# Router LayerNorm and router-weight copies moved from VectorE to ScalarE, with a new order of work on all engines

**Trace summary.** One profiled execution on the slowest core, in us unless ns is written; L12 is line 12 of the kernel. 1 busy time (PEld: TensorE's weight loads), 2 busy tenths in 40 slices (PEclk: granted clock), 3 DMA queues, 4 the chain that ended last, 5 costly groups with the idle time before them and its releaser, 6 DMA issues.

```text
span 3555.3 us, 56415 instructions
## 1 busy us (share of the span) xinstructions
PE 3160.4 (89%) x19904; PEld 1829.3 (51%) x19904; DVE 3162.4 (89%) x4573; ACT 2080.6 (59%) x3729; POOL 1752.6 (49%) x996
## 2 busy tenths in 40 slices
PE   3589999999999999999999999999999999989787
PEld 1155555555555555555555555555555555555555
DVE  2899999999999999999999999999999999999872
ACT  2556656655656665665665665665565666565542
POOL 1544555555455555455554455555545555555530
PEclk8698988898888898898989898889888889899786
DMA  4523444422434432344432344442344442244400
GB/s 128 139 78 75 113 100 116 108 77 76 109 96 116 112 83 78 98 101 111 116 97 80 77 108 104 116 107 74 79 110 96 116 112 80 78 100 99 95 4 7
DMA packets 206961, 335.10 MB, mean 94 GB/s; under 512 B 35836, under 2 KB 185436, under 8 KB 202588
## 3 DMA queue, kind: packets, MB, share of 16 engines
q1 hardware_dynamic: 202928, 329.17, 36.7%
q10 hardware_dynamic: 3756, 2.33, 0.2%
HBM read 268.38 MB, written 62.99 MB: 93 GB/s over the span
## 4 chain that ended last, share of the span: by engine, by line
PE 54%; DVE 29%; issue 9%; ACT 6%; DMA 1%; POOL 1%; SPq 0%; ACTq 0%; DVEq 0%; POOLq 0%
DVE u L857 14%; DVE u L850 6%; DVE mpad L982 5%; PE PS L1142 5%; PE PS L1040 5%; PE PS L1153 5%; PE PS L1145 4%; PE PS L1143 4%; PE PS L1084 4%; PE PS L1096 4%; PE PS L1189 3%; PE PS L1067 2%; PE PS L1171 2%; PE PS L1068 2%; PE PS L1074 2%
## 5 line engine op out<-in xcount | busy, mean ns | idle before, releaser
L554 POOL TENSOR_TENSOR u<-dtxr,Bb 128x788 f32<-128x788 f32 x768 | 1319.9, 1722 | 1424.7 <-DVE u L850 1179.5
L857 DVE TENSOR_TENSOR_SCAN u<-PS,u 128x394 f32<-128x394 f32 x1536 | 1445.5, 963 | 132.7 <-ACT PS L640 119.5
L640 ACT ACTIVATE PS<-dtr,negA 128x392 f32<-128x392 f32 x1536 | 901.1, 590 | 492.5 <-DVE u L857 478.8
L850 DVE TENSOR_TENSOR u<-u,Cb 128x788 f32<-128x788 f32 x768 | 866.0, 1128 | 1.1 <-DMA Cb<-scr 1.1
L1040 PE MATMUL PS<-u,sumR 128*32 128x394 f32 x3072 | 398.0, 595 | 52.3 <-DVE u L850 50.2
L982 DVE TENSOR_REDUCE mpad<-PS 99x4 f32<-99x788 f32 x384 | 364.6, 971 | 57.6 <-PE PS L1153 53.6
L1153 PE MATMUL PS<-kh,q 32*99 32x197 f32 x3072 | 309.6, 364 | 85.3 <-DVE mpad L982 63.7
L769 ACT ACTIVATE region<-PS 99x788 f32<-99x788 f32 x384 | 310.0, 830 | 119.8 <-PE PS L1171 118.6
L1153 PEld LDWEIGHTS PS<-kh,q 32*99 32x99 f32 x3072 | 212.9, 169 | 243.7 <-DVE mpad L982 86.3
L1171 PE MATMUL PS<-q,kh 32*99 32x197 f32 x3072 | 274.1, 357 | 30.2 <-ACT region L769 25.9
L1171 PEld LDWEIGHTS PS<-q,kh 32*99 32x99 f32 x3072 | 189.4, 166 | 127.9 <-ACT region L769 86.8
(11 more groups left out here) (132 smaller groups left out, 4529.3 us busy)
## 6 DMA issues: line engine op xcount, KB each, us to landing
dtr<-dts SPq DMA_DIRECT2D x384, 197.0 KB, 4.6
dtxr<-dxs SPq DMA_DIRECT2D x384, 197.0 KB, 5.2
region<-in_x_dram SPq DMA_DIRECT2D x32, 1176.0 KB, 5.2
Bb<-scr SPq DMA_DIRECT2D x512, 49.2 KB, 4.4
Cb<-scr SPq DMA_DIRECT2D x512, 49.2 KB, 4.5
dts<-dt SPq DMA_DIRECT2D x32, 591.0 KB, 3.0
dxs<-dtx SPq DMA_DIRECT2D x32, 591.0 KB, 3.6
hdump<-hT SPq DMA_DIRECT2D x32, 394.0 KB, 5.7
```

The lines of the kernel that those rows point to most:

```text
L554: TT(u[k % NU][:], dtxr[:, g:g + 2, :], Bb[:, m:m + 1, :].to_broadcast([128, 2, T]), ALU.mult).then_inc(input_term, u_done.step(k))
L640: A(images(PS[:, EB + i, 0:T])[:, :, 1:], images(dtr[:, SR * c + h + i, :])[:, :, 1:], ACT.Exp, scale=negA[:, c, h + i, m:m + 1]).then_inc ...
L850: TT(u[k % NU][:], u[k % NU][:], Cb[:, m:m + 1, :].to_broadcast([128, 2, T]), ALU.mult).then_inc(c_applied, hc_done.step(k))
L857: V.tensor_tensor_scan(u[k % NU][:, i, :], PS[:, EB + i, 0:T], u[k % NU][:, i, :], 0.0, ALU.mult, ALU.add).then_inc(scanned, h_done.step(( ...
```

**Starting point.**

| what | value |
|---|---|
| time, median of three runs | 3559.35 us |
| time of the profiled execution | 3557.15 us |
| span of its trace | 3555.3 us |
| TensorE busy | 3160.4 us, 89% |
| VectorE busy | 3162.4 us, 89%, 4573 instructions |
| ScalarE busy | 2080.6 us, 59% |
| GpSimd busy | 1752.6 us, 49% |
| mean granted clock of TensorE | 0.876 of full speed |
| chain that ended last | TensorE 54%, VectorE 29%, issue 9%, ScalarE 6% |

**Computes.**

```python
h = patches @ W.T + b; h = concat([cls, h]) + pos_embed          # 64 x 197 x 192

def mamba(x):
    xs, z = split(x @ w_in.T)
    xs = silu(depthwise_conv4(xs))
    delta_raw, bp, cp = split(xs @ w_xproj.T)                     # 1, 16, 16
    delta = softplus(delta_raw @ w_dt.T + b_dt)
    def step(h, dt, bt, ct, xt):
        h = exp(dt[:, :, None] * -exp(a_log)) * h + dt[:, :, None] * bt[:, None, :] * xt[:, :, None]
        return h, einsum('bn,bdn->bd', ct, h) + d_param * xt
    return (scan(step) * silu(z)) @ w_out.T

def ffn(x):                                                       # x is the router's LayerNorm output
    probs = softmax(x @ W_gate.T + b_gate)                        # 8 experts
    w, idx = top_k(probs, 2)
    dispatch = scatter(w, idx)                                    # t x 8
    a_down = einsum('td,nrd->tnr', x, A)                          # 8 experts x rank 16
    sparse = einsum('tno,tn->to', einsum('tnr,nor->tno', a_down, B_lora) * 2, dispatch)
    q, k, v = heads(x @ W_qkv.T + b_qkv + sparse)                 # 12 heads of 16
    return (softmax(q @ k.T * 0.25) @ v) @ W_proj.T + b_proj

h = layernorm(h + mamba(h))          # the router's LayerNorm
h = layernorm(h + ffn(h))
```

**Change tried.** Two pieces of the router's chain go from VectorE to ScalarE, and all four tables are written anew.

- `norm`: instead of VectorE's `(x - mean) * rs`, ScalarE computes `x * rs + (-mean * rs)` within `dev`. For that it first makes the negated means (`nm`) and four columns `-mean * rs` (`mr0` to `mr3`); then come the four tiles (`norm0` to `norm3`).
- `wr`: VectorE multiplied the router's weights by the reciprocal of their sum (`gp`) and copied each weight to 16 columns (`gwr`). Now ScalarE does both in four instructions, one per tile.
- The tables place the pieces of work at other steps. On TensorE, step 4 had six entries and now has three, and `q`, `k` and `v` come in another order. On VectorE, `conv2` follows `stats1`, and `conv1` moves from step 8 to 6.6. Score halves of one unit stand more often beside one another.

```diff
@@ -101,31 +101,32 @@
 STAGE = {"e": 2, "f": 1, "s": 0, "a": -1, "z": -2}
 
 PE_PLAN = {
-    0: ["f xz1"], 1: ["f xz2", "a out0"], 2: ["a out1"], 3: ["f xz3"],
-    4: ["f xz4", "a h1T", "a gate", "f xz5", "z proj0", "z proj1"], 6: ["a spread"], 7: ["a k0", "a q0"],
-    8: ["a v0", "a q1"], 9: ["f bc", "a k2"], 10: ["a s0", "a k1", "a s2", "a s1"],
-    12: ["a s4", "a s3", "a s5", "a s6", "a q2"], 13: ["a s7", "a s8", "e patch0", "a s9", "a v1"],
-    14: ["e patch1", "a s10", "a s11"], 15: ["a m", "a t0", "a t1"], 16: ["e xz0", "a t2", "a t3", "a pv0"],
-    17: ["a t4"], 18: ["a t5", "a pv1", "a t6", "a t7"], 19: ["a pv2", "a t8", "a t9"],
-    20: ["a pv3", "a t10", "a t11"], 21: ["a pv4", "a pv5"], 23: ["a r"],
+    1: ["f xz1", "a out0", "f xz2"], 2: ["a out1", "f xz3", "f xz4"], 3: ["a h1T", "a gate"],
+    4: ["z proj0", "f xz5", "z proj1"], 5: ["a spread", "a q0", "a q1"], 7: ["f bc"], 8: ["a q2"],
+    9: ["a k0", "a k1"], 10: ["a s0", "a k2", "a v0", "a s2"], 11: ["a s1"], 12: ["a s4"],
+    13: ["a s5", "a s6", "e patch0"], 14: ["a s3", "a s8"], 15: ["a s9", "a v1"],
+    16: ["a s7", "e patch1", "a s10", "e xz0", "a s11"], 17: ["a m", "a t2"],
+    18: ["a t1", "a t0", "a t3", "a pv0", "a t4", "a t5", "a pv1"], 19: ["a t6", "a t7"],
+    20: ["a pv2", "a t8", "a t9", "a pv3"], 21: ["a t10", "a t11"], 22: ["a pv4"], 23: ["a pv5", "a r"],
 }
 ACT_PLAN = {
-    0: ["f xz1"], 1: ["f xz2"], 3: ["a dev"], 3.5: ["f xz3"], 4: ["a h1T"], 4.5: ["f xz4"], 5.5: ["f xz5"],
-    6: ["a gate"], 7: ["a k0"], 7.5: ["f silu"], 8: ["z dev"], 8.5: ["a q1", "a q0"], 9: ["f bc"],
-    9.5: ["a k2"], 10: ["z fin", "a v0"], 10.5: ["a k1"], 11.5: ["f abs"], 12: ["f ep", "f square", "f relu"],
-    12.5: ["a q2"], 13.5: ["f lp", "f large"], 14: ["a v1"], 15.5: ["a e0", "a e1"], 16: ["e xz0", "a e2"],
-    16.5: ["a e3"], 17: ["a o0", "a e4", "a e5"], 18: ["a o1", "a e6", "a e7"], 18.5: ["a o2"], 19: ["a e8"],
-    19.5: ["a e9"], 20: ["a o3", "a e10"], 21: ["a e11", "a o4"], 22: ["a o5"], 23: ["a r"],
+    0: ["f xz1"], 2.5: ["f xz2"], 3: ["f xz3"], 3.5: ["a dev"], 4: ["a h1T"], 5: ["a gate", "f xz4"],
+    5.5: ["f xz5"], 6: ["a wr"], 6.5: ["f silu"], 7: ["z dev", "a q0"], 7.5: ["f bc"], 8.5: ["a q2"],
+    9.5: ["z fin"], 10: ["a k0", "a k1", "a q1"], 12: ["a k2"], 12.5: ["a v0"], 13: ["f abs", "f ep"],
+    13.5: ["f square"], 15.5: ["f lp"], 16: ["f large"], 16.5: ["f relu", "a v1"], 17.5: ["a e2", "a e1"],
+    18: ["a e0", "e xz0", "a e3"], 18.5: ["a o0", "a e4"], 19: ["a e5"], 19.5: ["a o1"],
+    20: ["a e6", "a e7", "a o2"], 20.5: ["a e8"], 21: ["a e9"], 21.5: ["a o3"], 22: ["a e10", "a e11", "a o4"],
+    22.5: ["a o5"], 23.5: ["a r"],
 }
 DVE_PLAN = {
-    1.3: ["a yz2"], 3.3: ["a stats0"], 4: ["a stats1"], 4.3: ["a norm"], 5: ["f conv2"], 5.6: ["a gate1"],
-    6.3: ["a gate2"], 7.3: ["a aw", "z res"], 8: ["f conv1"], 9: ["z stats"], 9.6: ["s yz0"], 11: ["a max0"],
-    11.3: ["a max2"], 11.6: ["a max1"], 12.3: ["a max3", "a max4", "a max5"], 13.3: ["a max6"],
-    13.6: ["a max7", "a max8"], 14.3: ["f chosen", "e hT0"], 15.3: ["a max9"], 15.6: ["a max10", "a max11"],
-    16: ["e hT1", "a m"], 18: ["s yz1", "e conv0"],
+    1: ["a yz2"], 2: ["a stats0"], 4: ["a stats1"], 4.3: ["f conv2"], 6: ["a gate1"], 6.3: ["a gate2"],
+    6.6: ["f conv1", "z res"], 7: ["a aw"], 7.3: ["z stats"], 10.6: ["s yz0"], 12: ["a max0"],
+    13.3: ["a max2"], 13.6: ["a max1", "a max4"], 15.3: ["a max5", "e hT0", "a max6"], 15.6: ["a max3"],
+    16: ["a max8"], 16.3: ["a max9"], 16.6: ["f chosen"], 17.3: ["e hT1", "a max7"], 17.6: ["a max10"],
+    18: ["a max11", "a m", "s yz1"], 20: ["e conv0"],
 }
 POOL_PLAN = {
-    3: ["z on"], 9: ["z shift"], 12: ["f series", "f small"], 13: ["f dt", "f dtx"],
+    0: ["z on"], 7: ["z shift"], 14: ["f series", "f small"], 16: ["f dt", "f dtx"],
 }
 
 
@@ -204,6 +205,8 @@
         mv = [sb(f"mv{k}", [ROWS, NTILE, 2]) for k in range(2)]
         rs = [sb(f"rs{k}", [ROWS, NTILE]) for k in range(2)]
         shift = sb("shift", [ROWS, NTILE])
+        nmean = sb("nmean", [ROWS, NTILE])
+        mshift = sb("mshift", [ROWS, NTILE])
         h1 = [sb(f"h1_{b}", [ROWS, NTILE, H1W]) for b in range(2)]
         hcat = sb("hcat", [128, 3, T])
         h1T = [hcat[:, 0, :], hcat[:, 1, :]]
@@ -306,24 +309,23 @@
         z_dve = Order(["res0", "res1"] + [f"ft{t}" for t in range(NTILE)] + [f"fv{t}" for t in range(NTILE)])
         attn_act = sem("attn_act")
         a_act = Order(v for g, w in plan_order(ACT_PLAN) if g == "a" for v in
-                      {"dev": ["ln0", "ln1"], "h1T": ["h1T0", "h1T1"],
-                       "gate": ["ge", "down"], "v0": ["v0", "v1"], "v1": ["v2", "v3"],
+                      {"dev": ["nm", "ln0", "ln1"] + [f"mr{t}" for t in range(NTILE)] + [f"norm{t}" for t in range(NTILE)], "h1T": ["h1T0", "h1T1"],
+                       "gate": ["ge", "down"], "v0": ["v0", "v1"], "v1": ["v2", "v3"], "wr": [f"wr{t}" for t in range(NTILE)],
                        "r": [f"lr{j}" for j in range(HC)] + ["er"]}.get(w, [w]))
         attn_dve = sem("attn_dve")
         a_dve = Order(v for g, w in plan_order(DVE_PLAN) if g == "a" for v in
                       {"stats0": ["st0", "st1"], "stats1": ["st2", "st3"] + [f"mv{t}" for t in range(NTILE)],
                        "gate1": ["gmx", "gd"],
                        "gate2": ["gc0", "gt0", "go0", "gx", "gm1", "ge1", "gc1", "gt1", "go1",
-                                 "gu", "gs", "gw", "gr", "gp", "gwr"],
-                       "norm": [f"norm{t}" for t in range(NTILE)],
+                                 "gu", "gs", "gw", "gr"],
                        "m": [f"qm{j}" for j in range(HC)]}.get(w, [w]) if w[:2] != "yz")
 
 
         READ = {"e_dve": (embed_dve, e_dve), "e_act": (embed_act, e_act), "f_act": (front_act, f_act),
                 "a_act": (attn_act, a_act), "a_dve": (attn_dve, a_dve), "z_dve": (end_dve, z_dve)}
         emptied_by = {"patch0": ("e_dve", "hT0"), "patch1": ("e_dve", "hT1"), "xz0": ("e_act", "tap0"),
-                      "bc": ("f_act", "bc"), "out0": ("a_dve", "norm1"),
-                      "out1": ("a_dve", "norm3"), "proj0": ("z_dve", "res0"), "proj1": ("z_dve", "res1"),
+                      "bc": ("f_act", "bc"), "out0": ("a_act", "norm1"),
+                      "out1": ("a_act", "norm3"), "proj0": ("z_dve", "res0"), "proj1": ("z_dve", "res1"),
                       "h1T0": ("a_act", "h1T0"), "h1T1": ("a_act", "h1T1"), "gate": ("a_dve", "gd"),
                       "down": ("a_act", "down"), "spread": ("a_dve", "aw"), "v0": ("a_act", "v1"), "v1": ("a_act", "v3")}
         for m in range(1, 2 * DC):
@@ -728,9 +730,19 @@
             def attn(a, what):
                 if what == "dev":
                     act.wait_ge(attn_dve, a_dve.count(a, f"mv{NTILE - 1}"))
+                    A(nmean[:], mv[0][:, :, 0], ACT.Copy, scale=-1.0).then_inc(attn_act, a_act.step("nm"))
                     A(rs[0][:], mv[0][:, :, 1], ACT.Ln, bias=eps_sb[:]).then_inc(attn_act, a_act.step("ln0"))
                     act.wait_ge(attn_act, a_act.count(a, "ln0"))
                     A(rs[0][:], rs[0][:], ACT.Exp, scale=-0.5).then_inc(attn_act, a_act.step("ln1"))
+                    act.wait_ge(attn_act, a_act.count(a, "ln1"))
+                    for t in range(NTILE):
+                        A(mshift[:, t:t + 1], nmean[:, t:t + 1], ACT.Copy,
+                          scale=rs[0][:, t:t + 1]).then_inc(attn_act, a_act.step(f"mr{t}"))
+                    act.wait_ge(attn_act, a_act.count(a, f"mr{NTILE - 1}"))
+                    for t in range(NTILE):
+                        A(h1[a.parity][:, t, 0:EMB], PS[0:ROWS, bank(f"out{t // 2}"), (t % 2) * EMB:(t % 2 + 1) * EMB],
+                          ACT.Identity, scale=rs[0][:, t:t + 1],
+                          bias=mshift[:, t:t + 1]).then_inc(attn_act, a_act.step(f"norm{t}"))
                 if what == "h1T":
 
                     if a.has(-1):
@@ -744,6 +756,14 @@
                     A(gk[0][:], gk[1][:], ACT.Exp).then_inc(attn_act, a_act.step("ge"))
                     act.wait_ge(attn_pe, a_pe.count(a, "down"))
                     A(ad, PS[:, bank("down"), 0:T], ACT.Copy).then_inc(attn_act, a_act.step("down"))
+                if what == "wr":
+                    act.wait_ge(attn_dve, a_dve.count(a, "gr"))
+                    if a.plus(2).exists:
+                        act.wait_ge(embed_pe, e_pe.count(a.plus(2), "patch1"))
+                    for t in range(NTILE):
+                        A(wrank[:, 128 * t:128 * t + 128].rearrange("p (n r) -> p n r", r=RANK),
+                          gk[2][:, t, :].rearrange("p (n o) -> p n o", o=1).to_broadcast([ROWS, NEXP, RANK]),
+                          ACT.Copy, scale=gsum[:, t:t + 1]).then_inc(attn_act, a_act.step(f"wr{t}"))
                 if what in ("v0", "v1"):
                     act.wait_ge(attn_pe, a_pe.count(a, what))
                     for t in (2 * int(what[1]), 2 * int(what[1]) + 1):
@@ -922,11 +942,6 @@
```

(15 more changed lines are left out.)

**Forecast.** VectorE was taken to pace the scan, TensorE close behind. Full relief gave 3559 - 72 = 3487 us; TensorE and ScalarE's longer run ahead of the decay tiles take back about 15 us: 3502 us, range 3440 to 3575.

**Effect.** The edit saved 5.5% of the run time.

The kernel now takes 3359.7 us (median of four runs, 3357.5 to 3362.6) against 3556.2 us before: a ratio of 0.945, with a 95% interval of 0.9432 to 0.9467. The profiled execution of after has a span of 3360.8 us. The forecast was 3502 us, with 3440 as its lower bound.

A forecast was written before the change was run, and what follows sets the result against it.

The forecast's parts named there:

- The relief of VectorE, as a sum of removed instructions: VectorE loses normalisation 52.0 us, copies 13.7 and small product 6.1: together 71.8 us, or 2.2 us a pair.
- The order, left without a price: In the new tables, what the new order gains or loses elsewhere has no price; the range 3440 to 3575 us holds it.
- ScalarE ahead of the decay tiles: ScalarE gains thirteen instructions a pair, some 4.3 us, in front of the decay tiles that VectorE waits for.
- the strongest way to a slower kernel: VectorE waits 3.2 us more a pair for decay tiles, outweighing its 2.2 us: 3590 us; slower by over 0.2%, chance 0.18.
- the 0.41 us that it took as a bound: On ScalarE, eight new instructions a pair, from PSUM or with a scale column, cost at most 0.41 us each.
- that cover: In the new tables, a convolution of VectorE beside ScalarE's normalisation should cover most of it.

**Why the prediction was right in direction and wrong in size.**

The prediction said 3502 us, from 3440 to 3575, and the kernel took 3359.7.

**The main cause.** The move and the new order pay in full only together. With both pieces moved and the old tables the kernel took 3571.0 us (+14), with the new tables and everything left on VectorE 3504.1 us (-53), and with both 3359.7 us (-196). In the new order the move is thus worth some 144 us, about twice the busy time that it takes off VectorE, and most of that is the normalisation: with it alone back on VectorE the kernel took 3464.5 us, 105 more, and VectorE was busy 5.1 us longer in a middle pair. The new order itself shortens TensorE's half-clock stretches, from 24 to 7 us of a pair, and VectorE's waits; how its gain divides between the two is not shown. The direction came out right partly by luck, since the step that it was forecast from makes the kernel slower where it stands alone.

**The relief of VectorE, as a sum of removed instructions.** This is the step that failed. The prediction subtracted 71.8 us, the busy time of the three removed groups, once, and let TensorE and ScalarE take back 15 us of it. In the old tables nothing of it came: a middle pair kept its 105.8 us although VectorE was busy 2.1 us less in it, for the chain went through TensorE for 53%, and VectorE's wait for decay tiles grew from 119.5 to 149.3 us. In the new tables VectorE sets the pace as long as the pieces stay on it (49% of the chain, TensorE 28%), and the same removal is worth twice its busy time: with the normalisation back on VectorE the convolutions took 284 us and not 202, because two of them in a pair then ran into GpSimd's input term of the scan (3.3 and 3.5 us for three instructions instead of 1.95). So the normalisation's 52 us carried 82 us of convolutions with it. The copies carried little as long as the normalisation was on ScalarE: with them back on VectorE the kernel took 3374.0 us, 14 more, for 20 us of work, and the convolutions took 216 us. With the normalisation on VectorE, moving the copies was worth 40 us (3504.1 to 3464.5). TensorE took nothing back: its busy time fell by 170 us with the same matmuls.

**The order, left without a price.** The prediction said that the tables could not be priced and let the range hold them; the range's lower end was 80 us too high. A part of the price stood in the clock column before the change: 0.89 in the middle means some 23 of 106 us at 1.2 GHz, in three stretches a pair. That those stretches cost time was shown by adding work: 23 extra matmuls a pair on TensorE, put where it waited ahead of them, lifted the clock from 0.876 to 0.959 and brought the old kernel from 3557.1 to 3474.2 us. With the new tables a middle pair has a clock of 0.97 without any filler. Both kernels show the price by themselves too: before has a pair of 102.0 us at 0.93 between pairs of 105.8 and 106.0 us at 0.89, after one of 102.0 us at 0.93 between pairs of 98.8 us at 0.97. But the clock is not all that the order does: with the old tables, both pieces moved and those extra matmuls the kernel took 3521.8 us at a clock of 0.954, and after is 162 us faster at 0.935. In that run VectorE waited 132 us for decay tiles and multiplied by C for 883 us; in after it is 73 and 797 us. That it is the order of score halves, q and v that shortens the stretches is read from the timelines; no run changed that piece of the tables alone.

**ScalarE ahead of the decay tiles.** The prediction added 4.3 us a pair and made this the strongest way to a slower kernel. ScalarE's busy time grew by 3.3 us a pair. The single tiles were longer than the 0.41 us that it took as a bound, 0.51 us for one of the normalisation, but they overlap: four of them took 1.72 us. In the old tables the mechanism was real: with the extra matmuls on TensorE, moving both pieces raised the wait for decay tiles from 57 to 132 us and the time from 3474.2 to 3521.8 us. In the new tables it does not appear: the scans wait 73 us for decay tiles, less than before. A convolution of VectorE, from 1779.05 us on, now stands beside the normalisation, from 1779.28 us on; the prediction had named that cover and was right in it. It had not named the wait in front: with the old tables ScalarE stood still 104 us for VectorE's means ahead of the normalisation, with the new ones 8 us.

**What this does not split.** The 90 us of the new tables with only the copies moved and the 83 us of the extra matmuls are close, but they are different kernels; VectorE was busier in the first than before the change (3187 us against 3162), so shorter waits and not less work made it faster. The multiplication by C also got shorter in the new tables, from 866 to some 800 us, since it meets GpSimd less: between 1000 and 2480 us of the trace 177 of 343 that stand by themselves overlap a GpSimd instruction before, and 137 of 363 after, and without one it takes 0.95 us in both. How much of the time that alone is worth was not tried. Nor was another place for the two pieces in the old tables tried. There ScalarE comes to the normalisation before the means are ready, so these 14 us are the price of the one place that was tried.

The Trainium skill, "SBUF — State Buffer", section "Who interferes with whom", says that a VectorE instruction with two inputs in SBUF contends with a GpSimd instruction that reads SBUF, that this is an exclusive lock, and that the order of issue decides which of them is blocked. The trace agrees: with the normalisation on VectorE, in the meeting at 1839.2 us, the convolution's first step began 0.02 us before GpSimd's term and took its usual 0.62 us, the term took 2.17 us instead of 1.72, and the second step took 1.96 us instead of 0.63.

**What to carry to other kernels.**

Read the clock column by stretch before pricing a change: where TensorE is on the chain and part of a pass runs at half clock, an order that shortens those stretches, or even filler work in its waits, can be worth more than the instructions a change removes. When an instruction moves, look at what then starts earlier or later behind it, and whether GpSimd is busy at that moment. Here work moved to another engine paid only where the order covered it there, so test the move and the order apart before believing either.

**What the runs showed of the hardware that was not expected.**

Extra matmuls made the old kernel faster: 1426 more instructions, busy for 205 us, on TensorE, and 83 us less in all; TensorE's whole busy time fell by 38 us. In the old kernel the clock fell from 2.4 to 1.2 GHz in the midst of 16 score matmuls of 32 rows, some 1.2 us behind a wait of only 1.73 us, while a wait of 1.57 us for ScalarE between matmuls of 128 rows, some 53 us later, was followed by the full clock. On ScalarE a single-column product with a scale column took 283 ns, more than the 194 ns of one on four columns with a constant scale.
